# Two weight slots, two halves of the tile list: a new order of the steps in two mixture-of-experts stages

**Profile.** How to read it: one execution, slowest core, us unless ns; L and a number is a source line. 1 busy time by engine, 2 the same in 40 slices (tenths; PEclk the granted TensorE clock), 3 DMA queues, 4 the chain that set the end, 5 groups by cost and what they waited for, 6 DMA issues and landing times. The chain is left out here.

```text
span 3198.8 us, 47731 instructions
## 1 busy us (share of the span) xinstructions
PE 2336.8 (73%) x11533; PEld 1763.3 (55%) x11533; DVE 1708.0 (53%) x4536; ACT 1455.5 (46%) x3766; POOL 1993.6 (62%) x1963
## 2 busy tenths in 40 slices
PE   1549999989997398870366666666666666699997
PEld 1226666667686387750244444444444435599996
DVE  6658898857787400017556665566566655410110
ACT  0246677645565133223544444344444434355553
POOL 1647777667775777746577777777777760133332
PEclk9979999999998599995676776777677777799998
DMA  6657777578886666763677777777777752463232
GB/s 215 230 163 217 222 228 214 173 228 263 248 262 212 212 213 218 242 217 99 203 201 207 203 205 204 202 203 204 200 205 202 207 159 77 159 180 90 50 74 64
DMA packets 365416, 605.79 MB, mean 189 GB/s; under 512 B 82338, under 2 KB 235179, under 8 KB 362384
## 3 DMA queue, kind: packets, MB, share of 16 engines
q0 software_dynamic: 101648, 270.35, 31.7%
q1 hardware_dynamic: 244992, 310.17, 30.0%
q10 hardware_dynamic: 18544, 22.59, 2.1%
HBM read 443.45 MB, written 164.32 MB: 190 GB/s over the span
## 5 line engine op out<-in xcount | busy, mean ns | idle before, releaser
L659 POOL DMA_INDIRECT agg_r_rows<-h_table,parts_and_x x832 | 839.0, 1008 | 290.1 <-issue 224.8
L715 PE MATMUL agg_r_sums<-agg_r_rows,agg_r_onehot 128*128 128x257 f32 x1664 | 667.2, 550 | 388.6 <-DVE agg_r_rows L697 346.2
L715 PEld LDWEIGHTS agg_r_sums<-agg_r_rows,agg_r_onehot 128*128 128x128 f32 x1664 | 414.2, 272 | 624.5 <-issue 550.7
L626 ACT ACTIVATE agg_r_gap<-iota,parts_and_x 128x128 f32<-128x128 f32 x832 | 286.7, 392 | 461.4 <-PE agg_r_sums L715 434.9
L697 DVE TENSOR_TENSOR agg_r_rows<-agg_r_rows,agg_r_rel 128x514 f32<-128x514 f32 x416 | 290.7, 699 | 299.3 <-DMA agg_r_rows<-h_table,parts_and_x 298.4
L688 DVE TENSOR_TENSOR acc<-acc,agg_r_sums 128x257 f32 (+1 forms) x836 | 353.5, 423 | 138.6 <-issue 56.8
L1555 POOL DMA_INDIRECT rl_buf<-r_table,kinds x288 | 322.9, 1121 | 132.9 <-issue 73.1
L1955 PE MATMUL f_pH<-f_xT,f_w 128*128 128x128 f32 x2816 | 351.7, 283 | 31.0 <-DMA f_w<-in_L_ffn_w 18.6
L1955 PEld LDWEIGHTS f_pH<-f_xT,f_w 128*128 128x128 f32 x2816 | 336.6, 196 | 63.1 <-issue 24.7
L1974 PE MATMUL f_pY<-f_w,f_hT 128*128 128x256 f32 x1408 | 328.2, 383 | 19.3 <-DMA f_w<-in_L_ffn_w 19.3
L2040 ACT ACTIVATE f_hT<-f_pH,f_b 128x128 f32<-128x128 f32 x704 | 198.3, 373 | 303.8 <-PE f_pH L1955 303.5
(11 more groups left out here) (404 smaller groups left out, 3406.4 us busy)
## 6 DMA issues: line engine op xcount, KB each, us to landing
agg_r_rel<-relation_rows SPq DMA_DIRECT2D x404, 260.0 KB, 3.3
relation_rows<-rl_buf SPq DMA_DIRECT2D x144, 260.0 KB, 3.3
relation_rows<-rm_buf SPq DMA_DIRECT2D x132, 260.0 KB, 3.4
relation_rows<-f_rr_buf POOLq DMA_DIRECT2D x78, 260.0 KB, 2.9
f_w<-in_L_ffn_W SPq DMA_DIRECT2D x28, 512.0 KB, 5.7
f_w<-in_L_ffn_W SPq DMA_DIRECT2D x14, 1024.0 KB, 5.4
agg_r_rows<-h_table,parts_and_x POOLq DMA_INDIRECT x832, 3.5
f_w<-in_L_ffn_w SPq DMA_DIRECT2D x38, 256.0 KB, 4.8
```

Source lines behind the costliest of these rows:

```text
L626: last = nc.scalar.activation(gap[:, n % HOT, t, :], c.iota[:, 0:P], ACT.Abs, bias=c.tab["b_near"][:, bass.ds(g * 2 + t, 1)])
L659: pool.indirect_dma_start(rows[:, n % SLOTS, t, :], None, table, bass.IndirectOffsetOnAxis(ap=indices[:, t:t + 1], axis=0)).then_inc(s_row ...
L715: last = nc.tensor.matmul(sums[:, (2 * n + t) % BANKS, 0:used], onehot[:, n % HOT, t, :], rows[:, n % SLOTS, t, 0:used], start=True, stop= ...
```

**Timings so far.**

- time, median of 3 runs: 3194.33 us (3190.97 to 3194.51)
- the profiled execution, its span: 3200.53 us, 3198.8 us
- busy PE / DVE / ACT / GpSimd: 2336.8 / 1708.0 / 1455.5 / 1993.6 us
- PE waiting for the first experts' weights before L1955 and L1974: 61.6 us, 45 times
- first weight load of the first experts, first result gather of the next stage: 1104.67 us, 1432.49 us
- first weight load of the second experts: 2743.94 us

**Computes.**

```python
logits = xt @ Wr + br
probs = jax.nn.softmax(logits, axis=-1)
top_p, top_idx = jax.lax.top_k(probs, TOP_K)
weights = top_p / top_p.sum(axis=-1, keepdims=True)
...
h = jax.nn.gelu(jnp.einsum('end,edh->enh', xe, W1) + b1[:, None, :], approximate=False)
y = jnp.einsum('enh,ehd->end', h, W2) + b2[:, None, :]
...
out = (weights[:, :, None] * sel).sum(axis=1)
```

**Patch.** Step t now works on tile t // 2 of the first half if t is even, and on tile t // 2 of the second half if t is odd. The list of tile numbers in the order of the steps is built once in each experts (`order`, and with one added, in bf16, `order_b`). The tables of experts and tokens by step are made from it, and the stores of the results go to the two halves in turn. Buffers, waits and the sizes of all transfers stay as they are.

```diff
@@ feed_forward
+        order, order_b = k.sb(f"{name}_order", [1, tiles]), k.sb(f"{name}_order_b", [P, tiles], BF16)
...
                 def stored(i, s):
                     sp.wait_ge(s_yb, 2 * i + s + 1)
-                    sp.dma_start(ys[bass.ds((i - 1) * (2 * P) + s * P, P), :], yb[:, s, :]).then_inc(s_st[s], 16)
+                    sp.dma_start(ys[bass.ds((i - 1) * P + s * (tiles // 2 * P), P), :], yb[:, s, :]).then_inc(s_st[s], 16)
...
                     for s in range(2):
-                        t = tiles - 2 + s
-                        sp.wait_ge(s_yb, t + 3)
-                        sp.dma_start(ys[t * P:(t + 1) * P, :], yb[:, s, :]).then_inc(s_st[s], 16)
+                        at = (s + 1) * tiles // 2 * P
+                        sp.wait_ge(s_yb, tiles + 1 + s)
+                        sp.dma_start(ys[at - P:at, :], yb[:, s, :]).then_inc(s_st[s], 16)
...
                 v.memset(same[:, :, 0:1], 0.0)
+
+                for s in range(2):
+                    half = slice(s * tiles // 2, (s + 1) * tiles // 2)
+                    v.tensor_copy(order[:, :].rearrange("p (a s) -> p a s", s=2)[:, :, s], c.iota[0:1, half])
+                    last = v.tensor_copy(order_b[:, :].rearrange("p (a s) -> p a s", s=2)[:, :, s], c.iota_b[:, half.start + 1:half.stop + 1])
+                st.link(last)
                 dve.wait_ge(s_rank, 1)
...
-                    v.tensor_tensor(tile_hit[:, q, :, :], bc(c.iota_b[:, 1:tiles + 1].unsqueeze(1), hits),
+                    v.tensor_tensor(tile_hit[:, q, :, :], bc(order_b[:, :].unsqueeze(1), hits),
                                     bc(split[:, 1, q, :].unsqueeze(2), hits), ALU.is_equal).then_inc(s_tiles, 1)
...
-                st.link(v.tensor_tensor(done[:, :, :], bc(c.iota[0:1, 0:tiles].unsqueeze(2), [1, tiles, ne]),
+                st.link(v.tensor_tensor(done[:, :, :], bc(order[:, :].unsqueeze(2), [1, tiles, ne]),
                                         bc(per[0:1, 3, :].unsqueeze(1), [1, tiles, ne]), ALU.is_ge))
```

**Outcome.** About level: a run takes 0.28% less time than it did.

The changed kernel takes 3185.69 us (median of 11 runs, 3181.59 to 3199.99) against 3197.35 us (median of 11, 3190.97 to 3202.68) for the kernel before: a ratio of 0.9972, 95% interval 0.9961 to 0.9983. The gain of 0.28% is about 9 us where 20 us were forecast.

A forecast was written before the change was run, and what follows sets the result against it. The prediction took GpSimd's 4.4 us steps to bound the first experts once loads landed in time. Gains of 12 and 8 us made 20 us, giving 3175 us, 8 times in 10 between 3166 and 3189.

The forecast's parts named there:

- two sets in neighbouring steps: First experts: experts of two or more tiles load twice in neighbouring steps; spaced loads would let 15 slow steps save 33 us.
- Loads landed in time: End of the first experts: with loads no longer late, last steps and stores need about 20 us instead of 28.
- GpSimd's pace: First experts: 4.4 us from one token gather to the next, capping the 33 us that TensorE alone could give back.
- 12 and 8 us: First experts: 12 us from an earlier last token gather, 8 us from a shorter way to the next stage.
- Number of sets: First experts: most experts loaded once, so some 13 sets of 1 MB instead of 19.
- The sum of 20 us: Whole kernel: total gain forecast, 12 us at the last token gather plus 8 us up to the next stage.
- The second experts gained nothing: Second experts: no gain claimed, as TensorE there is busy 100.00 of 100.00 us at full clock.
- The way to the other side that was named: First experts: late single loads slow GpSimd's gathers, no earlier end, copies and stores cost 3 us: 3197 us; no separate chance.

**Why the prediction was wrong.**

The direction was right and the size was not: a gain of 20 us was forecast (3175 us from a median of 3194.33), and the ratio of 0.9972 is a gain of about 9 us. The measured median, 3185.69 us, lies inside the stated range of 3166 to 3189, near its upper end.

In what follows "the stretch" is the time from the first weight load of the first experts to the first result gather of the next stage, read from one profiled execution of each kernel: 327.8 us before the change, 320.7 us after it.

**The main cause.** The kernel is faster because the first experts load 15 sets of weights instead of 19. It gains so little because each set that is left stalls TensorE as much as before: TensorE waited 2.2 us a reloaded set before the change and 2.5 us after it. The forecast took the stall for a matter of two sets in neighbouring steps, too much data at once. It is not. With 31 extra sets two steps apart, the stretch took 358.4 us; with the same number in neighbouring steps 355.5 us; with none 308.8 us. The stall comes from SyncE, whose own program is too long for a step in which it loads a set.

**Why a lone set is late.** SyncE reads two values from the table and branches, twice a step, and stores a tile, all in program order. In the changed kernel a W1 load went out 2.9 us after its slot was free, and the products that needed it went 5.3 us after that, 1.3 us late. In a stretch of that kernel where each second step loads a set, SyncE came to W1 every 10.0 to 11.0 us (1266.57 to 1319.34 us), from the second time on 2.6 us or more after the products that free it had ended; TensorE needs 8.0 us for two steps. With 31 extra sets two steps apart the round was 10.8 us in the mean of six, and in all six SyncE found everything done that it waits for: its own work set the pace. With all its branches and all its reads but that of slot 1's expert taken out, and the same 31 sets moved two steps apart, the load went out 0.4 us after the slot was free and the stretch fell from 358.4 to 322.1 us, while the DMA engines were busier (0.89 against 0.82). In the Trainium skill, "DMA: Bandwidth & Descriptors", section "Anatomy of one DMA — SWDGE (gpsimd) path", it stands that a semaphore wait happens on the issuing sequencer and the DMA engines only consume their queues. The 0.4 us agree with that: there SyncE stood at its wait when the slot came free. In the changed kernel it was no wait that held the load back but the work ahead of it in SyncE's program.

**The part of contention.** It is real and smaller. With 31 extra sets two steps apart and all relation tiles (the rows for the next stage) moved ahead of the steps, a 256 KB load landed after 2.9 us instead of 4.7, and a step took 5.0 us instead of 5.4, against TensorE's 4.0 us. But SyncE's round set the pace there too, 9.9 us for two steps with never a wait left, so it was not the sooner landing that set the pace; why that round is shorter without the relation tiles, no run shows. The same page, in "Latency and other measured facts", puts the latency of device memory at 0.2 us on average and 2 us at high load. The 1.8 us between the two medians is of that size, but no run here separates that latency from queueing.

**"Loads landed in time": the step that failed.** The forecast let GpSimd's pace alone set the end: last token gather at 1391 us instead of 1403.51, then some 20 us instead of 28 to the next stage, 12 and 8 us. With no reloads at all that is nearly what the chip does: the last gather starts at 1393.10 us, the next stage's first gather comes 22.7 us later, and the stretch is 308.8 us, 19.0 us below that of before. So the 20 us were the price of all 17 reloaded sets (measured 19.5 us, with the old order kept and the reloads left out). The change takes away four of them and got 7.1 us; the 13 others still cost 11.9 us. In the changed kernel the last token gather started at 1401.90 us, 1.6 us earlier instead of 12, and the next stage's first gather came 25.7 us later instead of 29.0. GpSimd was held back by TensorE's stalls: ahead of its token gathers it waited 9.7 us for TensorE, against 0.6 us without reloads.

**Number of sets.** 13 were estimated and 15 are loaded, 13 of them after the first two. The sum of 20 us did not use that number. By the average price in the stretch before, 19.5 / 17 = 1.1 us, the two are worth about 2 us, the lesser part of the miss.

**What held.** GpSimd's step of 4.4 us is a floor: without reloads TensorE waited 19.8 us for token rows after its first step, 17 times, and GpSimd 0.6 us for TensorE ahead of its token gathers. SyncE's round is close behind even then: TensorE waited for its word that a slot needs no load 11 times, 4.6 us. The order itself costs nothing to be seen: without reloads 308.8 us in the new order and 308.3 in the old. The second experts gained nothing from five sets of 2 MB less (438.9 us before, 439.3 after). The way to the other side that was named, lone loads that still land late every second step, is what happened from 1264 to 1328 us; the fewer sets kept the kernel from ending where it did.

**What stays open.** The two medians of all runs differ by 11.7 us, the ratio stands for about 9, and the stretch, one execution on either side, explains 7.1 us. The rest is within the interval (0.17 to 0.39%, 5 to 12 us), and no run was made for it. The experiments ran once each. The lighter SyncE was not tried with the changed kernel's own loads, nor with sets in neighbouring steps, where the DMA engines were busiest (0.95, 312 GB/s) and may be the next limit. Whether the reads of the table or the branches take SyncE's time was not separated.

**What to carry to other kernels.**

Before spacing out loads to hide them, take one load that already stands alone and split its wait: from the slot's last use to the issue, from the issue to the landing, and the window up to the need. If the first part is microseconds, spacing the loads need not hide it: here it did not. Then add up the issuing engine's own round (table reads, branches, stores ahead of the load) and compare it with a step of the compute; if it is the longer one, shorten it. And when a forecast rests on the next engine's floor, price what is left of the old stall as well: the floor is what one gets when all of it is gone.

**What the runs showed of the hardware.**

SyncE, which computes nothing, can set the pace of a stage. Its branches and register reads appear in no row, but 2.2 us pass between the issue of a store and that of a load whose slot had been free for 2.1 us at the start of that gap. With one set of three loads in two steps its round was 9.9 us with little else on the DMA engines (share 0.49) and 10.8 us beside other traffic (0.82), with nothing left to wait for; with a set in each step it was 6.0 us a step. DMA at a share of 0.89 and 291 GB/s with 31 extra sets ran steps of 4.4 us, faster than the 5.4 us at 0.82 and 255 GB/s: the prediction had read a high share of busy DMA beside a slow stretch as its cause, and with these loads, two steps apart, it was not the limit.
